# Starting a feed-forward stage on four of eight token tiles, and overlapping both of its ends

**Trace summary.** How to read it: one execution, slowest core, us unless ns; L and a number is a source line. 1 busy time by engine, 2 the same in 40 slices (tenths; PEclk the granted TensorE clock), 3 DMA queues, 4 the chain that set the end, 5 groups by cost and what they waited for, 6 DMA issues and landing times.

```text
span 1953.7 us, 27327 instructions
## 1 busy us (share of the span) xinstructions
PE 1838.7 (94%) x9452; PEld 1412.3 (72%) x9452; DVE 1363.7 (70%) x1908; ACT 1171.9 (60%) x2386; POOL 774.7 (40%) x693
## 2 busy tenths in 40 slices
PE   3899996999999999999999999999999999996787
PEld 2687885777777777787777777777777777774343
DVE  6654444778778776877787778768786877774655
ACT  3443444767666766767686668666766767672231
POOL 1830122346335623552463346335624543232211
PEclk9899998999999999999999999999999999997888
DMA  3233442344234423442353244234423432222001
GB/s 84 76 102 117 129 125 86 103 132 154 81 114 132 146 87 124 127 132 82 120 161 98 89 139 151 87 119 132 148 66 124 150 110 93 88 79 85 1 0 43
DMA packets 172617, 205.82 MB, mean 105 GB/s; under 512 B 11602, under 2 KB 116434, under 8 KB 172371
## 3 DMA queue, kind: packets, MB, share of 16 engines
q1 hardware_dynamic: 172498, 204.32, 33.5%
HBM read 200.35 MB, written 3.93 MB: 105 GB/s over the span
## 4 chain that ended last, share of the span: by engine, by line
PE 74%; DVE 10%; issue 7%; ACT 4%; POOL 2%; DMA 1%; SPq 1%; DVEq 0%; POOLq 0%; ACTq 0%
PE PS L1198 21%; PE PS L1252 17%; PE PS L1208 14%; PE PS L1241 8%; PE PS L1157 7%; DVE acc L889 4%; PE PS L1166 3%; PE PS L1219 2%; DVE total L934 2%; ACT acc L594 1%; DVE E L904 1%; POOL small L348 1%; POOL lstat L499 1%; DVE xb L808 1%; PE PS L1229 1%
## 5 line engine op out<-in xcount | busy, mean ns | idle before, releaser
L889 DVE SCALAR_TENSOR_TENSOR acc<-PS,par_all,acc 128x510 f32<-128x510 f32 (+2 forms) x480 | 355.9, 741 | 219.1 <-ACT acc L594 217.3
L614 ACT ACTIVATE E<-csb,bias_t 128x256 f32<-128x256 f32 (+1 forms) x1024 | 381.0, 448 | 95.8 <-PE PS L1241 89.2
L317 POOL TENSOR_TENSOR wo_lo<-wo_raw,wo_hi 128x512 fp32r<-128x512 f32 x128 | 164.2, 1283 | 508.0 <-ACT wo_hi L638 508.0
L904 DVE TENSOR_TENSOR E<-E,cbm 128x768 f32<-128x768 f32 x256 | 295.3, 1159 | 0.0
L1198 PE MATMUL PS<-xn_hi,wx_hi 128*128 128x512 f32 x640 | 267.7, 418 | 15.1 <-DVE acc L889 13.5
L1198 PE MATMUL PS<-xn_lo,wx_hi 128*128 128x512 f32 x640 | 252.3, 394 | 0.0
L1198 PE MATMUL PS<-xn_hi,wx_lo 128*128 128x512 f32 x640 | 251.6, 393 | 0.0
L335 POOL TENSOR_TENSOR sqsum<-sqsum,sq 128x512 f32<-128x512 f32 x112 | 147.4, 1316 | 179.2 <-ACT sq L633 177.7
L1208 PE MATMUL PS<-xn_hi,wg_hi 128*128 128x512 f32 x512 | 210.2, 410 | 0.0
L1241 PE MATMUL PS<-E,xT 128*64 128x256 f32 (+1 forms) x2048 | 199.2, 334 | 7.7 <-DVE E L904 6.9
L1252 PE MATMUL PS<-wo_hi,yn_hi 128*128 128x512 f32 x512 | 203.5, 398 | 3.1 <-POOL wo_lo L317 3.1
(11 more groups left out here) (169 smaller groups left out, 3406.8 us busy)
## 6 DMA issues: line engine op xcount, KB each, us to landing
csb<-cs_rows SPq DMA_DIRECT2D x128, 768.0 KB, 5.1
wo_raw<-out_wT_in SPq DMA_DIRECT2D x128, 256.0 KB, 2.7
wx_raw<-in_wT_in SPq DMA_DIRECT2D x80, 256.0 KB, 2.9
wg_raw<-in_wT_in SPq DMA_DIRECT2D x64, 256.0 KB, 2.9
xb_raw<-gate_wT_in SPq DMA_DIRECT2D x28, 256.0 KB, 2.9
xb_raw<-up_wT_in SPq DMA_DIRECT2D x28, 256.0 KB, 3.3
dw_raw<-down_wT_in SPq DMA_DIRECT2D x28, 256.0 KB, 2.7
total<-hid_in SPq DMA_DIRECT2D x2, 1024.0 KB, 6.9
```

What stands on the lines that cost most here:

```text
L317: nc.gpsimd.tensor_tensor(lo, value, hi.bitcast(F32), ALU.subtract).then_inc(done, 1)
L614: a = nc.scalar.activation(E[:, c % 2, b, h, ROWS[s]], csb[:, c % 2, h, b, ROWS[s]], ACT.Exp, bias=bias_t[:, 4 * (d % 2) + 2 * b + s, GH * ...
L889: nc.vector.scalar_tensor_tensor(out=dst, in0=by_batch(PS[:, BX, :])[:, :, 0:SEQ - k], scalar=tap_par(d, t, 3 - k), in1=dst, op0=ALU.mult, ...
L904: nc.vector.tensor_tensor(E[:, c % 2, b], E[:, c % 2, b], m, ALU.mult).then_inc(S["sc_done"], 1)
```

**Timings so far.**

- median of 3 runs: 1952.84 us (1950.63 to 1955.27)
- profiled execution: 1955.5 us, span 1953.7 us
- TensorE busy: 1838.7 us, 94%
- VectorE busy: 1363.7 us, 70%
- ScalarE busy: 1171.9 us, 60%
- GpSimd busy: 774.7 us, 40%
- mean granted TensorE clock: 0.972

**Computes.**

```python
x = hidden                                   # 4 x 256 tokens, 512 wide
xn = layernorm(x)
# Mamba2 block: in_proj, causal conv + silu, chunked scan over 128 heads, gate, RMS, out_proj
# feed-forward block, on the same xn:
nx = xn * rsqrt(mean(xn ** 2) + 1e-5) * ln_w
ff = (silu(nx @ gate_w.T) * (nx @ up_w.T)) @ down_w.T      # 1792 wide
x = x + mamba2(xn) + ff
xn = layernorm(x)
x = x + four_layer_net(xn) + xn @ (W * mask).T
```

**Modification.** It puts the first four token tiles through normalization and transposition alone, straight to `nx`: both normalizations are folded into one scale. The other four tiles, the transposes for the Mamba block (after a rescale by a ratio), dt's product and its sums are done inside the feed-forward stage, between tiles. The down products start their own banks, so the zero products are gone. The loop's first x projection comes ahead of the last down product, the bias transposes and the first gate product behind it; the second half's addition to `total` follows the first convolution, and the first convolution tap precedes the decay on ScalarE. The loads of constants come later, the first load of cumulative sums earlier. The banks and the buffers of the loop are placed differently.

TensorE, new order:

```diff
+CONSTS = 8
+EARLY = 2
+FIRST_T = 1
+DT_TILE = 7
...
+            def transposes(j, bank, made, done):
+                pe.wait_ge(S[made], j + 1)
                 for k in range(KT):
-                    a = mm(PS[:, 6 + h, :], d_w[:, k, :], xnT[:, k, h * 512:(h + 1) * 512], start=k == 0, stop=k == KT - 1)
-                a.then_inc(S["dt_done"], 1)
...
+                    t = nc.tensor.transpose(PS[:, bank, k * 128:(k + 1) * 128], xn_t[j][:, k * 128:(k + 1) * 128], ident[:])
+                t.then_inc(S[done], 1)
...
+            def beside(n):
+
+                pe.wait_ge(S["h_ready"], 1 + n + 1)
+                for i in range(2):
+                    if n < FIRST_T + 2:
+                        transposes(4 + 2 * (n - FIRST_T) + i, 4 + 2 * (n % 2) + i, "nx_made", "nxT_done")
+                    elif n < FIRST_T + 6:
+                        transposes(2 * (n - FIRST_T - 2) + i, 4 + 2 * (n % 2) + i, "xn_scaled", "xnT_done")
+                if n == DT_TILE:
+                    dt_product()
...
+            pe.wait_ge(S["early_loaded"], 16 * EARLY)
+            for j in range(4):
+                transposes(j, j, "nx_made", "nxT_done")
+            up_gate(0)
+            for n in range(2 * FT - 2):
+                up_gate(n + 1)
+                if FIRST_T <= n <= DT_TILE:
+                    beside(n)
+                down(n)
+            up_gate(2 * FT - 1)
+            down(2 * FT - 2)
+            pe.wait_ge(S["xn_split"], KT)
+            pe.wait_ge(S["const_loaded"], 16 * CONSTS)
+            pe.wait_ge(S["h_ready"], 2 * FT)
+            x_proj(0, 0, 0, 0)
+            down(2 * FT - 1)
+            bias_transposes()
+            gate(0, 0, 0, 0)
+            x_proj(0, 0, 0, 1)
             double(0, 0, 0)
```

ScalarE, between tiles and at the loop's start:

```diff
+            def rescale(j):
+
+                act.wait_ge(S["ratio_ready"], j // 4 + 1)
+                act.wait_ge(S["nxT_done"], j + 1)
+                nc.scalar.activation(xn_t[j][:], xn_t[j][:], ACT.Copy, scale=norm_s[:, 4, j:j + 1]).then_inc(S["xn_scaled"], 1)
...
+                if FIRST_T + 2 <= n < FIRST_T + 6:
+                    for i in range(2):
+                        copy_xnT(2 * (n - FIRST_T - 2) + i, 4 + 2 * slot + i)
+                if n + 2 < 2 * FT:
+                    high_gate_up(n + 2)
...
-                    if q < 2:
+                    if q < 2 and not after_first:
+                        first_tap(d, q)
+                        if q == 0:
+                            conv_tanh(d, 0)
+                            biases()
+                        decay(d, q, 0)
+                        if q == 1:
+                            gate_tanh(d, 0)
+                            conv_tanh(d, 1)
+                        decay(d, q, 1)
+                    elif q < 2:
                         decay(d, q, 0)
```

VectorE:

```diff
+            hidden_statistics(0)
+            low_gate_up(0)
+            normalize(0)
+            weigh_nx(0, 0)
+            weigh_nx(1, 1)
+            for j in range(2, 4):
+                low_nx(j - 2)
+                weigh_nx(j, j)
+            low_nx(2)
+            low_nx(3)
+            low_gate_up(1)
+            hidden_statistics(1)
+            for n in range(2 * FT):
+                ffn_tile(n)
                 if n == 0:
+                    normalize(1)
+                    for half in range(2):
+                        ratio(half)
+                elif n == 3:
+                    tables()
+                elif n == 4:
+                    for j in range(4, TT):
+                        low_nx(j)
+                elif n == DT_TILE + 1:
                     dt_clip()
-                elif n == 2:
-                    dt_sums()
+                elif n == DT_TILE + 2:
+                    dt_first_sums()
+                elif n == DT_TILE + 3:
+                    dt_second_sums()
+                elif n == FT:
+                    ffn_half(0)
...
+                        if not after_first:
+                            ffn_half(1)
```

GpSimd's split for the Mamba block, and the first load of the sums:

```diff
-            pool.wait_ge(S["xn_high"], 1)
-            nc.gpsimd.tensor_tensor(xn_lo[:], xnT[:], xn_hi[:].bitcast(F32), ALU.subtract).then_inc(S["xn_split"], 1)
-            pool.wait_ge(S["dt_done"], 2)
...
+            pool.wait_ge(S["trig_stored"], 32)
+            for kt in range(KT):
+                pool.wait_ge(S["xn_high"], kt + 1)
+                nc.gpsimd.tensor_tensor(xn_lo[:, kt], xnT[:, kt], xn_hi[:, kt].bitcast(F32), ALU.subtract).then_inc(S["xn_split"], 1)
...
+            sp.wait_ge(S["cs_stored"], 32)
+            sp.wait_ge(S["gu_done"], 2 * FT)
+            load_cs(0, 0, 0, 0)
             sp.wait_ge(S["dtT_done"], 1)
             load_g(0, 6)
             load_g(0, 7)
-            sp.wait_ge(S["cs_stored"], 32)
-            sp.wait_ge(S["down_done"], 1 + 2 * FT)
-            sp.wait_ge(S["ffn_in"], 3)
-            load_cs(0, 0, 0, 0)
```

More of the change, by code:

```diff
@@ L128, in program @@
         csb_loaded = [sem(f"csb_loaded{n}") for n in range(2)]
-        x_loaded = [sem(f"x_loaded{n}") for n in range(2)]
+        x_loaded = [sem(f"x_loaded{n}") for n in range(3)]
         block = ctx.enter_context(nc.Block())
@@ L152, in program @@
         d_bs = at("d_bs", WG_LO + 12288, [TOK])[:]
-        xn_t = [at(f"xn_t{n}", WX_LO + 4096 * n, [2, 512]) for n in range(2)]
+        xn_t = [at(f"xn_t{n}", WX_LO + 2048 * n + 4096 * (n // 4), [512]) for n in range(TT)]
         d_w = at("d_w", WX_LO + 8192, [KT, 128])
@@ L187, in _, with load_hidden, load_constants @@
             hid_v = hid.rearrange("(j p) n -> p j n", p=128)
[L188 to L195, removed]
+            def load_hidden(piece, first, end):
+                sp.dma_start(total[:, first:end, :], hid_v[:, first:end, :]).then_inc(x_loaded[piece], 16)
+            def load_constants():
+                for dst, src in ((par_all[:, :, 0:5 * XT], conv_par), (par_all[:, :, 5 * XT:5 * XT + CT], norm_par),
+                                 (lpar_all[:], layer_par), (blp[:], par_bin_lnl), (hsel[:], half_sel),
+                                 (hpar[:, 0:1], dt_bias), (hpar[:, 1:2], neg_a), (d_bc[:], d_row.to_broadcast([128, NH]))):
+                    sp.dma_start(dst, src).then_inc(S["const_loaded"], 16)
+                sp.dma_start(d_w[:], in_wT_v[:, :, DT0:DT0 + NH]).then_inc(S["dtw_loaded"], 16)
             def load_x(g, t):
@@ L230, in ffn_pairs @@
                         ffn_loads(2 * m + slot, slot)
+            load_hidden(0, 0, 2)
+            load_hidden(1, 2, 4)
+            for dst, src in ((ident[:], ident_in), (lnw[:], ln_w)):
+                sp.dma_start(dst, src).then_inc(S["early_loaded"], 16)
             load_gate_up(0, 0, 0)
+            load_hidden(2, 4, TT)
             load_gate_up(1, 1, 1)
             load_down(0, 0, 0)
-            ffn_pairs(1, 4)
+            load_constants()
+            ffn_pairs(1, 5)
+            sp.wait_ge(S["trig_step"], 50)
+            sp.dma_start(trig_d[:, 0], t_cos).then_inc(S["trig_stored"], 16)
+            sp.dma_start(trig_d[:, 1], t_sin).then_inc(S["trig_stored"], 16)
+            ffn_pairs(5, 7)
             sp.wait_ge(S["dt_dve"], DT_LINKS)
@@ L468, in double @@
                         split_g(g, CT - 1)
+                    if q == 2 and not after_first:
+                        split_g(0, CT - 2)
+                        split_g(0, CT - 1)
                     if q == 3 and after_first:
@@ L536, in ffn_tile, with high_gate_up, high_nx @@
-            def ffn_tile(n, slot, nth, more=True):
+            act.wait_ge(S["zeros_set"], 3)
+            nc.scalar.activation(small[:, 30:31], minus_half, ACT.Tanh)
+            def high_gate_up(n):
+                slot = n % 2
+                act.wait_ge(ffw_loaded[slot], 32 * (n // 2 + 1))
+                nc.scalar.activation(xb[:, slot, 0], xb_raw[:, slot, 1], ACT.Copy).then_inc(S["ff_high"], 1)
+            def high_nx(j):
+                cols = slice(j * 128, (j + 1) * 128)
+                act.wait_ge(S["nx_copied"], j + 1)
+                nc.scalar.activation(nx_hi[:, :, cols], nxT[:, :, cols], ACT.Copy).then_inc(S["nx_high"], 1)
@@ L552, in high_g @@
                 nc.scalar.activation(wg_hi[:, c], wg_raw[:, c], ACT.Copy).then_inc(S["wg_high"], 1)
[L554 to L560, removed]
+            high_gate_up(0)
+            for j in range(4):
+                high_nx(j)
+            high_gate_up(1)
+            for n in range(2 * FT):
+                t = n - (2 * FT - 10)
+                if t == 0:
+                    act.wait_ge(S["cs_stored"], 32)
+                ffn_tile(n)
+                if n in (1, 2):
+                    for j in range(4 * n - 4, 4 * n):
+                        rescale(j)
+                elif n == 3:
+                    for j in range(4, TT):
+                        high_nx(j)
+                elif n == DT_TILE:
                     act.wait_ge(S["dt_dve"], 2)
@@ L564, in _, with biases @@
                     nc.scalar.activation(d_ln[:], d_ln[:], ACT.Ln, bias=1.0).then_inc(S["dt_act"], 1)
-                elif n == 1:
```

(156 more changed lines are left out.)

161 lines of the change are left out of this document (49 added, 112 removed).

**After the run.** Faster: a run takes 1.6% less time than it did.

The kernel took 1920.63 us, median of 4 runs (1919.91 to 1922.79), against 1951.9 us before (the three runs of the table above and a fourth of 1950.97 us): a ratio of 0.9835, 95% interval 0.9821 to 0.9849. That is 31.3 us less, where 27.8 us had been forecast, and inside the range of 1911 to 1940 us.

The account below looks back on a forecast made before the run. TensorE was taken to bound the feed-forward stage and the loop, standing idle at two places. From 1952.8 us, 13 us at the start, 3 us between the halves and 12 us at the end gave 1925 us, range 1911 to 1940.

Parts of the forecast that it names:

- 13 us won at the start: Start of the feed-forward stage: first projection 35 us earlier, less 14 us of returning work and 8 us of new waits.
- The first projection would start at about 20 us, 35 us earlier.: Kernel start: with only four token tiles first, the first projection moves from 55.64 us to about 20 us.
- The weight split was slow because of GpSimd's subtract.: Before the first projection: VectorE's two weight splits, 10.84 us together under GpSimd's large subtract, held it last.
- The moved work would come back on a full TensorE, 14 us of it.: Between the stage's projections: transposes, about 6.5 us when packed, and dt's product, 7.1 us, return on TensorE.
- New waits in the stage would cost 8 us.: Stage: evictions ahead of the next weight's split, dt's exponential and logarithms ahead of a tanh; estimated 8 us.
- The middle of the stage would win 3 us.: Between the halves: zero products and the running total's wait go, 4.1 us idle and 2.1 us busy; 3 us gained.
- At the end the wait for the convolution would go, 12 us, with about 5 us left before the third x projection.: Stage end: the loop's projections waited 15.1 us, mostly on the convolution behind the decay; gain 12 us, about 5 us remaining.
- Halved clock: Stage end: about 2 us of halved clock after the idle stretch is also saved, within the 12 us gain.
- Which of the end's edits matters.: Stage end: first tap ahead of decay, sums loaded some 9 us earlier, last down product, bias transposes and gate filling the gap.
- The strongest way to the other side: Evictions, table loads, GpSimd's splits cost ten early tiles 3 us or more each, loop start still waits; 1958 us; slower: 0.05.

**Why the prediction was right, and which terms were off.**

The forecast was 1925 us, from 13 us won at the start, 3 us between the halves and 12 us at the end. The kernel took 1920.63 us against 1951.9 us, 31.3 us less.

The main cause of the gain is that TensorE no longer stands idle at both ends of the feed-forward stage: its first gate and up product starts at 17.33 us instead of 55.64 us, and its waits from the last down products to the loop's fourth projection fell from 15.9 us to 5.0 us. With the end alone put back as it was, the kernel took 1933.45 us: 19.3 us below the kernel before, and that is the start's share; the other 12.8 us is the end's. No work of size was removed, TensorE's busy time went from 1838.7 to 1831.7 us.

- **The first projection would start at about 20 us, 35 us earlier.** Right in kind, too small: it started at 17.33 us, 38.3 us earlier. The hidden rows come in smaller pieces, so the statistics began at 4.39 us instead of 6.60 us, and the gate and up weights were loaded early enough to be split before the normalization needed VectorE.
- **The weight split was slow because of GpSimd's subtract.** Right, and shown alone: with one wait added to the kernel before, which lets the split go first, it took 1944.46 us, 8.3 us less, and the first projection came at 47.19 us instead of 55.64 us. So over 40% of the start's 19.3 us needed no reordering. The rest belongs to the other parts of the new start together, the prologue beside the projections, the missing zero products and the earlier loads; how it divides among them was not tried.
- **The moved work would come back on a full TensorE, 14 us of it.** Right in kind: dt's product was busy for 7.0 us inside the stage and the 48 transposes for 6.3 us. With dt's product and 32 transposes done twice, 10.4 us of work, the stage grew by 8.2 us, and 1.7 us of the difference was a fall of the clock that came in one of the two executions only.
- **New waits in the stage would cost 8 us.** Right in kind, too large: TensorE's waits for a tile's operands in the stage grew from 2.8 us to 9.2 us, 6.4 us more. No single wait exceeded 1.8 us. The forecast put them down to evictions and to dt's exponential and logarithms ahead of a tanh, and for part of them that is so: the waits of 1.20 us at 116.55 us and 0.79 us at 125.80 us stand behind a tanh that came behind dt's activations and the table loads around them. But 5.4 us of the 9.2 us stand behind VectorE operations that took longer beside one of GpSimd, by their times the same collision as at the first weight split, and the forecast had GpSimd's splits only in the case against it. In the kernel after:

```profile
76.99 1.60 POOL L423 TENSOR_TENSOR t<-t,t 128x512 f32<-128x512 f32 x1
77.38 1.75 DVE L867 TENSOR_TENSOR h_lo<-f_h,h_hi 128x512 fp32r<-128x512 f32 x1
79.19 0.55 PE L1242 MATMUL PS<-dw_hi,h_hi 128*128 128x512 f32 x1 [1.83 <-DVE h_lo L867]
...
127.09 2.41 POOL L453 TENSOR_TENSOR xn_lo<-xnT,xn_hi 128x1024 fp32r<-128x1024 f32 x1 [48.51 <-ACT xn_hi L600]
127.14 2.90 DVE L904 TENSOR_SCALAR d_r<-d_t,hpar 128x1024 f32<-128x1024 f32 x1
```

The split `h_lo` takes 0.69 us otherwise, and the scaling `d_r` took 0.79 us in the kernel before. A scan that began 0.15 us behind GpSimd's next split (2.49 us) took 2.62 us, and its neighbours 0.43 us. Four splits `nx_lo` from 69.62 us on took 5.27 us together. The waits behind such operations are 0.78 and 1.83 us at 76 to 79 us, 1.59 us at 135.84 us and 1.23 us at 145.53 us. No run moved GpSimd's work away from them.
- **The middle of the stage would win 3 us.** Right: the wait for the running total went from 2.4 us to 0.3 us and four zero products of 1.0 us are gone, 3.1 us. All in all the start and the stage together won 19.8 us in the trace where 16 us were forecast: 38.3 us, less 7.0 and 6.3 us of moved work and 6.4 us of waits, plus 3.1 us in the middle, less 0.8 us of clock (2.6 us were lost to half clock in the stage before, 3.4 us after); 1.1 us is not placed.
- **At the end the wait for the convolution would go, 12 us, with about 5 us left before the third x projection.** Right in kind, a little small: 14.3 us up to the fifth projection. The waits left are 3.22 us before the third projection and 1.75 us before the fourth. Halved clock was to give 2 us of the 12 and gave 2.7: behind the idle stretch of the kernel before, the granted clock was 0.50 until 315 us and 0.80 over the next 5 us, and 0.73 and 0.93 from 325 to 335 us, 4.3 us lost; after, it was 0.93 over 277 to 300 us, 1.6 us lost.
- **Which of the end's edits matters.** The prediction named them together, and that is how they act. With the sums loaded late alone the kernel took 1928.27 us, with the decay ahead of the first tap alone 1928.6 us, with TensorE's old order alone 1925.37 us: 7.6, 8.0 and 4.7 us, 20.3 us in sum, where all together, with the place of the second half's addition, lost 12.8 us. ScalarE's queue joins them. Its first taps stand behind biases (from TensorE's transposes) and decays (from the loaded sums), and TensorE waits for the taps. The Trainium skill, page "TensorE: Matmul & The Clock Gate", section "Architectural detail: the array is 16× 32×32, not 1× 128×128", calls ScalarE's and VectorE's queues strictly first in, first out. The trace agrees: with the sums late, a tap ran at 291.82 us, behind decays that had waited 8.70 us for the first sums, where with the sums early it ran at 283.30 us.
- **The strongest way to the other side** was a loss of 3 us or more in each of ten early tiles. Such waits did come, but only seven of them were over 0.3 us, and the largest was 1.8 us.

Not settled: 1.1 us of the stage's length, and the difference between the profiled pair (32.7 us) and the medians (31.3 us).

**What to carry to other kernels.**

When a stage bound by TensorE has a serial prologue, ask how little of it the first product needs, and run the rest between products: expect back the full length of whatever TensorE must do there (8.2 us for 10.4 us of doubled work, most of the difference being clock), and count as gain only the idle time that is removed. Before reordering, look for a short VectorE operation that takes eight times its usual length beside a GpSimd one; here one wait was worth 8.3 us. Look again after reordering: moved work can bring the two engines together at new places, as 5.4 us of waits in this stage show. Where an in-order queue carries both a critical operation and one that waits for a transfer, the order, the transfer's time and the producer's order have to be moved together: single undo experiments each lose much of the gain, and their sum (20.3 us here) is more than the whole (12.8 us).

**What the runs showed of the hardware beyond what was expected.**

The granted clock fell between 80 and 85 us to 0.71 after a stretch in which TensorE had stood idle for 0.78 us and 1.83 us around a short set of transposes, and it was back at 1.00 at 85 us. With the end put back the same stretch read 0.77. With the transposes doubled, TensorE had idled for 1.85 us in one piece and the clock stayed at 1.00. Neither the work nor the shape of the wait decides it alone: with only the sums loaded late and with only TensorE's order at the end put back, two kernels whose stage is the same, TensorE had idled for 1.6 us and 0.3 us around the transposes in both, and the granted clock over 80 to 85 us was 0.66 in the first and 1.00 in the second. Such a fall, to half clock for some 3 us, costs 1.7 us, and it can stand in one of two single executions that are compared.

The column of the granted clock can miss a slow stretch. With the transposes doubled it reads 1.00 from 15 to 25 us, yet the products of 512 columns there start 0.43 us apart until 23.1 us, and 0.23 us apart behind it; with TensorE's order put back it is the same. After, where the column shows 0.81 and 0.85, they are 0.43 us apart until 21.5 us. The distance between starts of equal products is the safer reading.

The part of the kernel behind the loop runs at a granted clock of 0.7 to 0.9 and its length differs between executions of kernels that are the same there: from the first transposes there to the end of the span 163.5 us after (1921.0 - 1757.5), 164.4 us before, 160.5 us with the decay put first (1922.2 - 1761.7). The stretch in front of it, from the last x projection, varied from 39.4 to 41.3 us. Differences of under 4 us between two single profiles are therefore read at a landmark inside the loop.
